# A two-branch transformer block: M of the first pair half by DMA, weight conversions moved to body 0, and the loop reordered

**Profiler page.** How to read it: one execution, slowest core, us unless ns; L and a number is a source line. 1 busy time by engine, 2 the same in 40 slices (tenths; PEclk the granted TensorE clock), 3 DMA queues, 4 the chain that set the end, 5 groups by cost and what they waited for, 6 DMA issues and landing times.

```text
span 1241.2 us, 33237 instructions
## 1 busy us (share of the span) xinstructions
PE 1135.3 (91%) x12560; PEld 829.3 (67%) x12560; DVE 1014.4 (82%) x1986; ACT 815.3 (66%) x1816; POOL 366.9 (30%) x263
## 2 busy tenths in 40 slices
PE   5459899999999999999999999999999999999997
PEld 4346676766676776767676676767667666776764
DVE  5767988889798888979798897979889788878754
ACT  4547586767758576775857677585767758577442
POOL 4340333312333331333333123333313233330300
PEclk9998899999999999999999999999999999999998
DMA  8351140302003030210303020030303104020000
GB/s 243 100 204 40 48 137 19 120 34 102 34 17 135 17 119 34 102 34 23 129 17 119 34 102 34 19 134 17 119 34 102 37 14 135 0 86 20 1 18 18
DMA packets 43686, 85.32 MB, mean 69 GB/s; under 512 B 6176, under 2 KB 14976, under 8 KB 43520
## 3 DMA queue, kind: packets, MB, share of 16 engines
q1 hardware_dynamic: 43648, 84.80, 20.5%
HBM read 76.15 MB, written 8.63 MB: 68 GB/s over the span
## 4 chain that ended last, share of the span: by engine, by line
PE 29%; DVE 28%; ACT 24%; issue 14%; POOL 1%; DMA 1%; DVEq 1%; ACTq 1%; SPq 0%; POOLq 0%
PE hid L912 13%; PE y L912 10%; ACT hid L446 6%; ACT decay L492 4%; DVE hid L620 4%; ACT gv_h L468 4%; DVE hid L618 4%; PE u_lora L912 2%; DVE C_l L646 2%; DVE gv_l L630 2%; PE ring L912 2%; ACT C_h L504 2%; DVE Ct L642 2%; DVE x L688 2%; DVE st L669 2%
## 5 line engine op out<-in xcount | busy, mean ns | idle before, releaser
L912 PE MATMUL hid<-xT_h,w_h 128*128 128x256 f16 x1024 | 281.4, 275 | 3.6 <-ACT hid L446 1.9
L912 PE MATMUL hid<-xT_l,w_h 128*128 128x256 f16 x1024 | 281.1, 275 | 0.0
L912 PE MATMUL hid<-xT_h,w_l 128*128 128x256 f16 x1024 | 281.1, 274 | 0.0
L446 ACT ACTIVATE hid<-hid,b1s 128x256 f32<-128x256 f32 x512 | 205.8, 475 | 61.1 <-DVE gv_l L630 37.1
L912 PE MATMUL y<-w_h,gv_h 128*128 128x512 f16 x512 | 197.2, 385 | 0.0
L912 PE MATMUL y<-w_l,gv_h 128*128 128x512 f16 x512 | 196.8, 384 | 0.0
L466 ACT ACTIVATE gv_h<-hid 128x512 f16<-128x512 f32 x128 | 80.0, 625 | 159.5 <-DVE hid L618 159.5
L912 PE MATMUL u_lora<-a,gv_h 128*128 128x128 f16 x1024 | 152.1, 222 | 19.1 <-ACT gv_h L468 8.9
L646 DVE TENSOR_TENSOR C_l<-Ct,C_h 128x512 f16<-128x512 f32 x128 | 108.9, 893 | 60.5 <-ACT C_h L504 57.1
L912 PE MATMUL y<-w_h,gv_l 128*128 128x512 f16 x512 | 149.2, 380 | 0.0
L492 ACT ACTIVATE decay<-decay,acol 128x128 f32<-128x128 f32 x480 | 144.7, 386 | 5.9 <-DMA decay<-mscr 5.7
(11 more groups left out here) (193 smaller groups left out, 2515.3 us busy)
## 6 DMA issues: line engine op xcount, KB each, us to landing
decay<-mscr SPq DMA_DIRECT2D x60, 512.0 KB, 5.5
xin<-in_x SPq DMA_DIRECT2D x16, 512.0 KB, 3.5
kin<-in_ctx_T SPq DMA_DIRECT2D x16, 512.0 KB, 8.8
vin<-in_ctx_tok SPq DMA_DIRECT2D x16, 512.0 KB, 3.6
xres<-in_x SPq DMA_DIRECT2D x16, 512.0 KB, 8.1
out<-xoo SPq DMA_DIRECT2D x16, 512.0 KB, 2.8
stage<-in_w1t SPq DMA_DIRECT2D x3, 1024.0 KB, 5.0
xoo<-in_w2t SPq DMA_DIRECT2D x2, 1024.0 KB, 10.0
```

Of the source, the lines that this page charges most:

```text
L446: act.activation(hid[:, int(second), i % 2, k * T:(k + 1) * T], H[i % 2][:, k * T:(k + 1) * T], ACT.Gelu_apprx_tanh, bias=b1s[:, 2 * i + k ...
L912: return pe.matmul(out_, l, r, start=start, stop=stop, skip_group_check=True)
```

**Timings so far.**

| | before |
|---|---|
| median of 3 runs (lowest to highest) | 1244.13 us (1242.1 to 1246.41) |
| profiled execution, its own time | 1242.88 us |
| its span | 1241.2 us |
| TensorE busy (matmuls) | 1135.3 us, 91% |
| VectorE busy | 1014.4 us, 82% |
| ScalarE busy | 815.3 us, 66% |
| GpSimd busy | 366.9 us, 30% |
| granted TensorE clock, mean | 0.987 |

**Computes.**

```python
def mlstm(q, k, v, Wi, bi, Wf, bf, ln_scale):          # 16 heads of 32
    x = concatenate([q, k, v], axis=-1)
    ig, fg = x @ Wi + bi, x @ Wf + bf                  # per head
    log_f = log_sigmoid(fg)
    log_D = where(tril, cumsum differences of log_f, -inf) + ig
    max_log_D = max(log_D, axis=-1)
    D = exp(log_D - max_log_D)
    C = (q @ k.T) / sqrt(dh) * D
    Cn = C / (maximum(abs(C.sum(-1)), exp(-max_log_D)) + EPS)
    h = Cn @ v
    return (h - mean) * rsqrt(var + EPS) * ln_scale    # per head

def ffn(x, W_r, b_r, W1, b1, W2, b2, A1, B1, A2, B2):   # 512 -> 2048 -> 512
    probs = softmax(x @ W_r.T + b_r)                    # 8 experts, top 2
    base1 = x @ W1.T + b1
    for k in range(2):                                  # the two chosen experts
        z1 = (x @ A1) * onehot_k
        h = gelu(base1 + z1 @ B1 * 2)
        z2 = (h @ A2) * onehot_k
        res += w_k * (h @ W2.T + b2 + z2 @ B2 * 2)
    return res

x = x + tanh(g_xattn) * mlstm(layernorm(x), ctx, ctx, ...)
x = x + tanh(g_ffn) * ffn(layernorm(x), ...)
```

**Change tried.** The diff makes these edits:

- TensorE spreads only units 0 and 1 of pair 0's M (`m_rows(2)` and `m_rows(3)` go); units 2 and 3 come by the DMA through DRAM, which now starts body -1 on the queue, and their 16 exps move behind `c_high(m, 0)` in step 3.
- Six weights (jobs 4 to 9) are converted in body 0, where four were; job 6 is staged in the third buffer.
- In the loop: `weighted(m, 2)` goes ahead of `rests` in step 3; `evacuate(m, 0)` goes ahead of the gelu of step 4; the table of exp and ln is loaded ahead of `hi` in step 6; the low parts of kT and vaug go from GpSimd to VectorE; GpSimd's cast of vaug waits for the norm of the pair before.

```diff
-        place = [0, 1, 2, 0, 1, 2, 1, 2, 2, 2]
+        place = [0, 1, 2, 0, 1, 2, 2, 2, 2, 2]
-        WSLOT = {(-2, 7): (0, 1), (-1, 3): (2,), (-1, 4): (3,), (-1, 5): (4,), (-1, 6): (5,),
-                 (0, 0): (6,), (0, 1): (7,), (0, 3): (8,), (0, 5): (9,)}
+        WSLOT = {(-2, 7): (0, 1), (-1, 3): (2,), (-1, 4): (3,), (0, 0): (4,), (0, 1): (5,), (0, 2): (6,), (0, 3): (7,),
+                 (0, 4): (8,), (0, 6): (9,)}
...
             def spread_m(n):
-                for j in range(4):
+                for j in range(4) if past(n - 1) else (2, 3):
...
                 if isinstance(t, int) and t == -1:
+                    spread_m(0)
                     sp.dma_start(xres[:, :, :], x_d[0]).then_inc(ld_r.sem, 16)
                     weights(3)
                     load(1)
-                    for j in (4, 5, 6, 7):
-                        weights(j)
+                    weights(4)
+                    weights(5)
...
                 if isinstance(t, int) and t == 0:
-                    weights(8)
-                    weights(9)
+                    for j in (6, 7, 8, 9):
+                        weights(j)
...
 # gpsimd
                     if past(m - 1):
                         pool.wait_ge(av_p.sem, av_p.at(m - 1, 4))
+                        apart(pool, m - 1, passed)
+                        pool.wait_ge(xn_d.sem, xn_d.at(m - 1, 2))
...
-                    pool.wait_ge(cp_v.sem, cp_v.at(m, 1))
-                    apart(pool, m, passed)
-                    pool.tensor_tensor(vaug[1][:, :, :, 0:DH], v4, vaug[0][:, :, :, 0:DH], ALU.subtract)\
-                        .then_inc(cp_v.sem, 1)
                     causal(m, 0)
...
                     pool.tensor_copy(kT[0][:, :, :], kin[:, :, :]).then_inc(cp_k.sem, 1)
-                    pool.wait_ge(cp_k.sem, cp_k.at(p, 1))
-                    apart(pool, p, passed)
-                    pool.tensor_tensor(kT[1][:, :, :], kin[:, :, :], kT[0][:, :, :], ALU.subtract).then_inc(cp_k.sem, 1)
 # scalar
-                            decays(m, ((0, range(8)), (1, range(8)), (2, range(4))))
+                            decays(m, ((0, range(8)), (1, range(8))))
+                        if ok(m) and past(m - 1):
+                            decays(m, ((2, range(4)),))
...
                     if i == 4 and ok(m):
                         c_high(m, 2)
+                        evacuate(m, 0)
                     if i != 1 and ok(t):
                         gelu(t, i, False)
-                    if i == 4 and ok(m):
-                        evacuate(m, 0)
...
+                    if i == 3 and ok(m) and not past(m - 1):
+                        decays(m, ((2, range(8)), (3, range(8))))
...
+                    if i == 6 and ok(p):
+                        act.preload_act_table_set("natural_log_exp_and_others")
                     if i >= 1 and ok(t):
                         hi(t, i - 1)
...
                     if i == 6 and ok(p):
-                        act.preload_act_table_set("natural_log_exp_and_others")
 # vector
                     if i in (3, 4) and ok(m):
-                        decayed(m, 4 * (i - 3))
+                        weighted(m, 4 * (i - 3))
+                        low_parts(m, 4 * (i - 3))
                     if i == 4 and ok(m):
                         center(m, 0)
-                        decayed(m, 6)
+                        weighted(m, 6)
+                        low_parts(m, 6)
+                    if i == 4 and ok(p):
+                        dve.wait_ge(cp_k.sem, cp_k.at(p, 1))
+                        tt(kT[1][:, :, :], kin[:, :, :], kT[0][:, :, :], ALU.subtract).then_inc(cp_k.sem, 1)
...
                             dve.bn_aggr(bn[:, 0, 1, 6:8], bn[:, 0, 1, 0:6]).then_inc(ln1.sem, 1)
+                        if ok(m):
+                            dve.wait_ge(cp_v.sem, cp_v.at(m, 1))
+                            tt(vaug[1][:, :, :, 0:DH], vin[:, :, :].rearrange("p b (h e) -> p b h e", e=DH),
+                               vaug[0][:, :, :, 0:DH], ALU.subtract).then_inc(cp_v.sem, 1)
                         if ok(t):
                             router(t, True)
...
+                    if i == 3 and ok(m):
+                        weighted(m, 2)
                     if i > 0 and ok(t):
                         rests(t, i - 1)
                     if i == 3 and ok(m):
-                        decayed(m, 2)
+                        low_parts(m, 2)
 # tensor
-                        if isinstance(t, int) and t == -1 and i == 2:
-                            m_rows(2)
-                            m_rows(3)
```

More of the change, by code:

```diff
@@ L292, in spread_m @@
                 sp.wait_ge(mx_d.sem, mx_d.at(n, 3))
-                if past(n - 2):
-                    sp.wait_ge(m_bc[3].sem, m_bc[3].at(n - 2, 16))
+                if past(n - 1):
+                    sp.wait_ge(m_bc[3].sem, m_bc[3].at(n - 1, 16))
                 sp.dma_start(mscr, MT[:, :]).then_inc(m_wr.sem, 16)
-                sp.wait_ge(m_wr.sem, m_wr.at(n - 1, 16))
-                for j in range(4):
+                sp.wait_ge(m_wr.sem, m_wr.at(n, 16))
+                for j in range(4) if past(n - 1) else (2, 3):
                     if past(n - 1):
@@ L482, in decays @@
                 for j, hs in js:
-                    if isinstance(m, int) and m == 0:
+                    by_pe = isinstance(m, int) and m == 0 and j < 2
+                    if by_pe:
                         act.wait_ge(mb_p.sem, j + 1)
                     else:
-                        act.wait_ge(m_bc[j].sem, m_bc[j].at(m - 1, 16))
+                        act.wait_ge(m_bc[j].sem, m_bc[j].at(m - 1 if j < 2 else m, 16))
                     if j == 0:
@@ L490, in decays @@
                         d = unit(j)[:, h, :]
-                        src = m_psum(j, h) if isinstance(m, int) and m == 0 else d
+                        src = m_psum(j, h) if by_pe else d
                         last = act.activation(d, src, ACT.Exp, bias=acol[:, 8 * j + h:8 * j + h + 1], scale=-1.0)
@@ L580, in body @@
                         squares(m, 0)
-                    if i == 2 and ok(m):
+                    if i == 2 and ok(m) and past(m - 1):
                         decays(m, ((2, range(4, 8)),))
+                    if i == 6 and ok(p):
+                        act.preload_act_table_set("natural_log_exp_and_others")
                     if i >= 1 and ok(t):
                         hi(t, i - 1)
-                    if i == 2 and ok(m):
+                    if i == 2 and ok(m) and past(m - 1):
                         decays(m, ((3, range(8)),))
                     if i == 6 and ok(p):
-                        act.preload_act_table_set("natural_log_exp_and_others")
                         act.wait_ge(gat_s.sem, gat_s.at(p, 2))
@@ L630, in rests, with weighted @@
                 tt(gv[1][:, i % 2, 0, :], h0, gv[0][:, i % 2, 0, :], ALU.subtract).then_inc(lo_d.sem, 1)
-            def decayed(m, r0):
+            def weighted(m, r0):
                 for r in (r0, r0 + 1):
@@ L643, in decayed, with low_parts @@
                         ALU.mult, ALU.mult).then_inc(c_d.sem, 1)
+            def low_parts(m, r0):
                 for r in (r0, r0 + 1):
+                    dve.wait_ge(c_d.sem, c_d.at(m, r + 1))
                     dve.wait_ge(c_hi.sem, c_hi.at(m, r + 1))
@@ L804, in body @@
                         dve.wait_ge(mx_d.sem, mx_d.at(p, 1))
[L805 to L808, removed]
+                        if past(p - 1):
+                            dve.wait_ge(m_wr.sem, m_wr.at(p - 1, 16))
+                        if isinstance(p, int) and p == 1:
+                            dve.wait_ge(mb_p.sem, 2)
                         dve.tensor_tensor_scan(MT[:, :], aT[:, :], aT[:, :], -3.0e38, ALU.max, ALU.max)\
@@ L1144, in m_rows @@
                 pe.wait_ge(mx_d.sem, mx_d.at(0, 2))
-                if j >= 2:
-                    pe.wait_ge(dec_a.sem, j - 1)
                 for h in range(8):
```

**Forecast.** TensorE was taken to bound the kernel once the pipeline is full. From 1244 us, 18 came off for loop waits and 7 for the start, and 3 were added for VectorE: 1222 us, range 1206 to 1238.

**Effect.** The kernel now needs 2.8% more time.

| | before | after |
|---|---|---|
| median (lowest to highest) | 1243.3 us of 4 runs (1242.1 to 1246.41) | 1281.84 us of 4 runs (1271.75 to 1295.01) |
| profiled execution, its own time (span) | 1242.88 us (1241.2) | 1271.75 us (1270.0) |
| granted TensorE clock, mean | 0.987 | 0.977 |

The change made the kernel slower: the ratio of the times is 1.0279, with a 95% interval of 1.0179 to 1.0379 (the slowest run, more than 1.5% above the fastest, is left out of the ratio). The times after lie 23 us apart, those before 4 us, and the profiled execution after is the fastest of its four.

A forecast was written before the change was run, and what follows sets the result against it.

The forecast's parts named there:

- The loop's gain: TensorE's waits in the loop: two thirds of 22 us vanish, about 15 us, or 18 over all the bodies.
- 3 for VectorE: Low parts of kT and vaug on VectorE: 2.7 us per pair, mostly in gaps; 0.2 us per pair charged, 3 us.
- the wait for the gate term: TensorE's 8.7 us wait behind the Ln in the loop; loading the log-exp table ahead of the hi casts should cut it.
- those for Ct (8.6) and u (4.7): TensorE's loop waits for a weighted score and an evacuated u; two Ct ahead of rests, evacuate ahead of a gelu, cut them.
- The rival that VectorE's 2.7 us per pair lands on the chain: Chain from sums to hi to TensorE's second products: 16 pairs cost 43 us against 25 gained; slower by over 0.3%: 0.08.
- The start: Ahead of the loop: some 11 us cut from the chain, about 4 given back in body 0, net 7 us gained.
- 11 us gained ahead of body 0: At the start: half of M through DMA, its exps after the first score casts, two conversions out of body -1.
- about 4 given back in it: Body 0 takes the two conversions on an already full VectorE, costing about 4 us.
- The write of M for pair 1: At the start: 5.66 us behind queued weight loads, counted among the work to be cut.

**Why the prediction was wrong.**

Forecast was 1222 us with a range of 1206 to 1238; measured were 1281.84 us.

**What failed: the sum held only work and waits, and not where the code lies.** The prediction counted the f32 matmuls that TensorE no longer runs for the second half of pair 0's M as time saved, and nothing else. They are also 66 instructions ahead of TensorE's loop. Without them the loop of 1614 instructions starts 208 instructions into a 16 KB block of code, where it started 18 in, and touches eight blocks of 256 for seven. This is the main cause of the slowdown: 63 packets of code are fetched anew (88 for 25), seven of the profiled execution's 12 further passes take 75.7 to 79.6 us where the others take 70.8, and this is 45.7 us. Two stops of TensorE in each such pass, 4.5 us at the longest, make up 35.8 us of it; and in each pass the granted clock falls, in a stop or just behind it, to 1.2 GHz, the lower of its two levels, for 3.4 to 6.8 us. The proof is that 120 idle instructions (waits that are already met) ahead of the loop, which bring it back to seven blocks, made the changed kernel 1228.16 us, with 25 packets and no such stop. With 24 of them, too few to leave the eighth block, it took 1347.84 us in its one run; and 200 of them in the kernel before, which push its loop into an eighth block, took that to 1356.64 us. In these three kernels with eight blocks the second stop comes 48, 24 and 38 instructions into the loop, each time at the end of the loop's first block.

The Trainium skill bears on this, in "Runtime: NRT & Kernel Launch", section "Instruction fetch mechanics": code comes in blocks of 16 KiB or 256 instructions, TensorE has 128 KiB for it, and a taken branch whose target lies outside a window of two blocks waits for a fetch. The packets of 16 KB, one per 255 instructions, and the stops right behind the branch agree; the window of two does not, for a loop in seven blocks ran 12 passes without a fetch. From the Trainium skill's 128 KiB comes the estimate that eight blocks fit exactly; here a loop that touched eight fetched none or one in five of 12 passes of the changed kernel, and 8 to 10 in every other pass behind the first. The same section of the Trainium skill also says that the cost of crossing a block is mostly hidden, and the packets ahead of the changed kernel's loop caused no such stop: the one wait for "issue" there is the 8.05 us for the last weight.

**The loop's gain was forecast as 18 us less 3 for VectorE, and is larger.** With the reorderings of the loop alone the kernel took 1220.03 us, and its 13 passes 23.3 us less than before. The steps were right: the wait for the gate term fell from 8.7 to 5.0 us in the passes, and those for Ct (8.6) and u (4.7) went, though waits for gv_h grew from 7.9 to 13.1 us. The rival that VectorE's 2.7 us per pair lands on the chain (1262 us) is not what happened, near as its number is. The subtracts cost 2.42 us per pair, and VectorE's busy time still fell, from 1014.4 to 1002.1 us: 27 of its 128 subtracts for the low part of C had run beside GpSimd's subtract of kT and taken 1640 ns where others took 687; with that gone from GpSimd all take 688.

**The start was forecast to gain 7 us, and loses.** The claim was 11 us gained ahead of body 0 and about 4 given back in it. In the profiled execution the loop starts 4.7 us later: 5.9 us are gained between the first spread of M and body 0, body 0 takes 9.1 more, and M's spread starts 1.5 later, about 1.0 of it because VectorE's new subtract of kT stands on the chain there. By the runs, moving two conversions gave 3.8 us ahead of body 0 and cost 8.2 in it, because step 7 of TensorE waits 8.05 us for the last weight, which VectorE now reaches only behind its whole step 6. The term was mis-sized: it charged VectorE's time for two conversions, 4.4 us, and not the place of the last one. With the weights where they were, the kernel took 1223.81 us for 1228.16, both with the 120 idle instructions ahead of the loop. Taking half of M from TensorE gave 1.5 us and not the 6.4 us of its matmuls: the first C_h came 4.7 us earlier, but the exps that were moved behind it took 4.5 us of ScalarE, which came to its next weight at 38.84 us where it had been 38.67. The write of M for pair 1 did get faster, 1.4 us for 5.66, as forecast; that lies in the 3.8 us.

With its code in place, by the 120 idle instructions, the changed kernel's 1228.16 us lies inside the forecast range. That is luck: the passes gave 20.9 us where 15 were forecast, and the start lost time where 7 us were to be gained.

What stays open: whether it is the eighth block that counts or a start near a block's end, since at this length the two come together; and why the changed kernel fetched code in only seven of 12 passes when the two others did in all (its loop ends 30 instructions into the eighth block, theirs 40 and 54). The scatter of its times, 1271.75 to 1295.01 us, would fit with another number of long passes in each run, but only one was profiled. And the passes with half of M by DMA stay 0.2 us longer than with the loop edits alone, in TensorE's wait for gv_h (15.4 us for 13.1); that was not pursued.

**What to carry to other kernels.**

A hardware loop on an engine should be measured in blocks of code as well as in time: count the instructions that one pass holds and where in a block it starts, since an edit far ahead of the loop can move it over an edge. The sign in a profile is a count of packets in the instruction queue that grew, with waits for "issue" just behind the branch; idle instructions ahead of the loop, where the engine waits anyway, tell whether that is it. The word "issue" alone does not: here it also stood for the wait for a weight. And when work is moved to a body with room on average, look at which step waits for the last piece.

**What the hardware showed that was not expected.**

- A loop of TensorE in eight blocks of code instead of seven cost 7 to 11 us per pass of 71 to 72 us where every pass fetched (79.0 to 82.4 us), by 8 to 10 packets of 16 KB and two stops; where seven of 12 passes fetched, 5 to 9 us in each of them.
- With the low parts of kT and vaug taken from GpSimd (2461 and 2053 ns there, 1219 and 1202 ns on VectorE), an unchanged subtract of VectorE, C_l, went from 893 to 688 ns, 26 us in all. Before, 27 of the 128 C_l ran at the same time as GpSimd's subtract of kT and took 692 to 2622 ns, 1640 on average; 99 met nothing on GpSimd and took 677 to 693.
